# A four-block transformer kernel on one core: the order of address reads and row loads, and the placing of filler matmuls, around a routing plan

## The diff under test

The four addresses are no longer read ahead: each of the blocks 0 to 3 is issued right behind the read of its address, and the wait for the scatters stands behind the first read. The fillers ahead of PE's wait for the plan are 14 instead of 16, and those behind it 16 instead of 4. Nothing else differs.

```diff
-ROWS_FIRST = 4
...
             sp.wait_ge(plan_dve, PLAN)
-            first = [row_of(k) for k in range(ROWS_FIRST)]
-            sp.wait_ge(rows_scattered, 16 * B * NT)
-            for k, row in enumerate(first):
+            for k in range(4):
+                row = row_of(k)
+                if k == 0:
+                    sp.wait_ge(rows_scattered, 16 * B * NT)
                 load_row(k, row)
             for k in (4, 5):
                 load_row(k, row_of(k))
...
             pe.wait_ge(ew_loaded, 16)
-            keep_busy(16)
+            keep_busy(14)
             pe.wait_ge(plan_dve, PLAN)
             experts = {0: tile_expert(pe, 0), 1: tile_expert(pe, 1)}
-            keep_busy(4)
+            keep_busy(16)
             pe_turn(pe, 0)
             pe_up(pe, 0)
             pe_turn(pe, 1)
```

## The program it belongs to

```python
router_logits = x @ Wr
router_probs = softmax(router_logits)
expert_idx = argmax(router_probs)            # one expert per token
p_max = max(router_probs)
h = gelu(x @ W1[e] + b1[e])                  # D=128 -> F=512, for the chosen e
out = p_max * (h @ W2[e] + b2[e])            # back to 128
x = x + tanh(g_ffn[1]) * out
```

## Where the time went without the edit

| what | value |
|---|---|
| median of 3 runs | 304.97 us (303.2 to 308.83) |
| profiled execution, its own time | 305.4 us |
| its span, first to last instruction | 303.4 us |
| mean granted TensorE clock | 0.944 |
| PE busy | 245.3 us (81% of the span) |
| PEld busy | 140.2 us (46%) |
| DVE busy | 201.7 us (66%) |
| ACT busy | 157.4 us (52%) |
| POOL busy | 97.3 us (32%) |

### Profiler output for the unedited kernel

How to read it: one execution, slowest core, us unless ns; L and a number is a source line. 1 busy time by engine, 2 the same in 40 slices (tenths; PEclk the granted TensorE clock), 3 DMA queues, 4 the chain that set the end, 5 groups by cost and what they waited for, 6 DMA issues and landing times.

```text
span 303.4 us, 7276 instructions
## 1 busy us (share of the span) xinstructions
PE 245.3 (81%) x2653; PEld 140.2 (46%) x2656; DVE 201.7 (66%) x536; ACT 157.4 (52%) x367; POOL 97.3 (32%) x224
## 2 busy tenths in 40 slices
PE   2169677568389898989999999999899888389993
PEld 1025522433126333355544555454444443079993
DVE  4695348863367998788989997879782125326662
ACT  2115473365312876476755868766677413036661
POOL 4101332372215533142444345213221213004554
PEclk9999799977859999999999999999999999559999
DMA  4599832302920015041020310611202000666500
GB/s 109 149 226 295 223 102 87 91 3 64 236 39 2 1 42 160 0 81 30 15 77 20 81 40 22 197 40 43 59 3 70 11 11 9 175 200 161 169 25 9
DMA packets 29983, 25.61 MB, mean 84 GB/s; under 512 B 5428, under 2 KB 25067, under 8 KB 29949
## 3 DMA queue, kind: packets, MB, share of 16 engines
q1 hardware_dynamic: 18973, 17.14, 21.3%
q10 hardware_dynamic: 10240, 6.95, 8.8%
q0 software_dynamic: 736, 1.07, 1.1%
HBM read 14.82 MB, written 10.64 MB: 84 GB/s over the span
## 4 chain that ended last, share of the span: by engine, by line
PE 40%; DVE 23%; DMA 12%; ACT 7%; issue 6%; POOL 6%; SPq 5%; POOLq 0%; DVEq 0%; ACTq 0%
DMA qs<-q_parts 8%; PE psB L605 8%; PE psC L605 8%; DVE nmx L1501 7%; PE psA L605 6%; PE psX L610 4%; PE psD L610 3%; PE psG L605 3%; PE psG L610 2%; ACT pT L1176 2%; DMA k_parts<-k1p 2%; SPq L502 2%; DMA pT<-row_dram 1%; DVE ks L1641 1%; DVE nmx L1358 1%
## 5 line engine op out<-in xcount | busy, mean ns | idle before, releaser
L1501 DVE TENSOR_REDUCE nmx<-psB 128x1 f32<-128x512 f32 x128 | 82.5, 678 | 18.9 <-PE psB L605 18.2
L1176 ACT ACTIVATE pT<-psA 128x512 f32<-128x512 f32 x128 | 70.8, 598 | 13.0 <-PE psA L605 11.9
L605 PE MATMUL psB<-ks,qs 112*128 112x512 bf16 x128 | 46.4, 393 | 12.1 <-DMA qs<-q_parts 9.8
L605 PE MATMUL psA<-qs,ks 115*128 115x256 bf16 x256 | 44.4, 274 | 1.1 <-ACT pT L1176 0.7
L605 PE MATMUL psC<-pT,v_live 128*32 128x256 f32 x512 | 30.9, 381 | 0.3 <-ACT ou L1184 0.3
L605 PEld LDWEIGHTS psA<-qs,ks 115*128 115x128 bf16 x256 | 21.0, 97 | 20.4 <-ACT pT L1176 8.4
L605 PEld LDWEIGHTS psB<-ks,qs 112*128 112x128 bf16 x128 | 11.3, 97 | 33.1 <-DMA qs<-q_parts 12.5
L1948 POOL DMA_INDIRECT out_rows<-pT x15 | 14.8, 983 | 27.9 <-DVE pT L1625 26.4
L605 PEld LDWEIGHTS psC<-pT,v_live 128*32 128x32 f32 x512 | 15.5, 109 | 12.2 <-issue 3.4
L1218 ACT ACTIVATE pT<-psA,b_tiles 128x128 f32<-128x128 f32 x32 | 9.3, 368 | 18.6 <-PE psA L605 18.6
L605 PE MATMUL psG<-k1p,onesb 128*128 128x512 bf16 x49 | 14.1, 399 | 2.9 <-issue 2.9
(11 more groups left out here) (227 smaller groups left out, 479.5 us busy)
## 6 DMA issues: line engine op xcount, KB each, us to landing
row_dram<-blank ACTq DMA_DIRECT2D x13, 330.0 KB, 5.3
ks<-k_parts SPq DMA_DIRECT2D x16, 192.0 KB, 3.2
w1s<-in_L_ffn_W ACTq DMA_DIRECT2D x9, 256.0 KB, 3.2
k_parts<-k1p SPq DMA_DIRECT2D x4, 384.0 KB, 2.6
qs<-q_parts SPq DMA_DIRECT2D x16, 96.0 KB, 3.4
w1s<-in_L_ffn_W SPq DMA_DIRECT2D x6, 256.0 KB, 2.8
k_parts<-k1p SPq DMA_DIRECT2D x4, 256.0 KB, 2.9
pT<-row_dram SPq DMA_DIRECT2D x15, 66.0 KB, 3.0
```

The lines of the kernel that those rows point to most:

```text
L605: return nc.tensor.matmul(o, l, r, start=start, stop=stop, **k)
L1176: nc.scalar.activation(pT[:, o:o + 512], psA[:, (i % 2) * 512:(i % 2) * 512 + 512], ACT.Exp).then_inc(*probs.step(b, f"e{g}_{i}"))
L1501: nc.vector.tensor_reduce(nmx[:, col:col + 1], psB[:, (i % 2) * 512:(i % 2) * 512 + 512], AX_X, ALU.max, negate=True).then_inc(*maxima.ste ...
```

## Timing with the edit

The kernel now needs 1.0% less time.

| | before | after |
|---|---|---|
| median, 20 runs each | 306.02 us (302.68 to 311.43) | 302.43 us (300.0 to 306.77) |
| ratio after / before | | 0.9899, 95% interval 0.9868 to 0.993 |
| profiled execution, own time (span) | 305.4 us (303.4) | 302.5 us (300.5) |
| mean granted TensorE clock | 0.944 | 0.958 |

The change makes the kernel about 1.0% faster, some 3 us; the interval excludes no change, and it excludes a gain of 2%.

The account below looks back on a forecast made before the run. The bound was taken as the wait for the first row blocks plus about 6.7 us of PE work at half clock. Up 2 coming 3.35 us earlier took 305.4 to 302.05, forecast as 302.0, range 299.4 to 305.0.

Parts of the forecast that it names:

- Reads and issues on SP: SP behind the plan: first issue at 260.1 against 261.11, then every 1.09; block 0 gains 1.0 us, block 1 0.5.
- Fillers ahead of the plan: PE before the plan: 14 instead of 16 gain nothing; pause 3.16 instead of 2.71 us, clock counted as lost again.
- Fillers behind the plan: PE from 259.97: clock back after 4.1 us, 10 fillers slow and 6 at full clock, the last ending at 265.5.
- What is late next: PE behind the fillers: up 0 at 266.15 on a fast clock, up 2 at 269.6 instead of 272.94.
- the rival in which the clock is back about when the fillers end: PE's fillers all slow, ending at 266.7; up 2 at 270.8, gain 2.15, 303.2 us; chance 0.20.
- the rival with the rows as the bound: Clock never falls or returns within the first fillers; block 1 bounds up 0, gain 4.7, 300.7 us; chance 0.20.
- A wait of DVE for block 1 that ends after the fillers: Sign on DVE that the forecast is wrong and the rows are the bound; no size given.
- Sum: Up 2 comes 3.35 us earlier and the rest moves forward whole, giving 302.05 or 301.6; forecast 302.0.
- The slow rival: All 16 fillers on PE run slow without bringing the clock back, old course repeats 1.24 later: 306.6 us; chance 0.08.

Follow-up runs that it names:

- fillers alone: Against the kernel before: 14 fillers ahead of the plan and 16 behind, old order of row reads kept; 302.05 us, ratio 0.998.
- the change again: The change unaltered, run and profiled a second time, against the kernel before; 303.17 us, ratio 0.9914.
- 8 behind: Against the change: 8 fillers behind the plan instead of 16; 303.7 us, ratio to the kernel before 0.9932.
- rows alone: Against the change: fillers back to 16 ahead and 4 behind, new row order kept; 303.93 us, ratio to the kernel before 0.9976.
- 16 ahead: Against the change: 16 fillers ahead of the plan instead of 14; 302.41 us, ratio to the kernel before 0.9968.
- one stream: Against the change: 38 fillers ahead of turn 0, PE's plan wait and reads behind turn 1, DVE copies tile 0 first; 303.01 us, ratio to before 0.9897.

## Afterwards

### Why the prediction was right

The forecast was 302.0 us with a range of 299.4 to 305.0; measured were 302.43 and a ratio of 0.9899, where the sum's 3.35 of 305.4 was 1.1%. The path was the right one: the fillers behind the plan keep the slow clock off up 0 and up 1, in one of the two profiles PE pays with fillers that end late, and the rest moves forward. But the number is a middle between two courses that the kernel takes, and not a course that a profile showed; that the two average to it is in part luck.

- *Reads and issues on SP.* Right: first issue 1.53 after the plan (1.69 forecast), a pitch of 1.11 (1.09), block 1 there at 5.78 and 5.98, inside the range of 4.6 to 6.9. Taking its late end was too careful, and did not matter. The wait for the last scatter is there too: it landed at 259.62 in the second profile, an estimated 0.5 behind SP's first read (258.28 + the 0.81 of the earlier trace rows), for 0.6 to 0.8 forecast.
- *Fillers ahead of the plan.* Their price was right: they end at 256.24, ahead of the plan. The pause was 3.15 for 3.16. The step "I count it as lost again" was half right: lost in one execution, kept in the other.
- *Fillers behind the plan.* Here a term was mis-sized. I took 4.1 us from the resumption to the return of the clock, hence 10 slow fillers and an end 7.1 after the plan. It took 5.7 in the first profile, 14 were slow, and turn 0 came at 7.84; in the second none was slow. With no filler ahead it took 4.3 and 4.4, near the 4.1 (the clock is back at 267.50 and 263.78 there, by 0.75 of 267 to 268 and 0.61 of 263 to 264). The Trainium skill's rule ("TensorE: Matmul & The Clock Gate", Part 1), that the number of slow matmuls changes from run to run and should not be fitted, was the better guide: 14 and 0 in two executions of one kernel.
- *What is late next.* Up 2 was forecast at 269.59 - 258.41 = 11.2 after the plan by the chain. It was 12.14 and 10.23 by the timeline, 12.29 and 10.40 by the chain; the forecast lies between. The first is nearest to the rival in which the clock is back about when the fillers end, the second is the rival with the rows as the bound, whose 6.4 for up 0 was measured as 6.58. A wait of DVE for block 1 that ends after the fillers stood in the prediction as a sign that it is wrong, and the second profile shows it. From up 0 to up 2 the sum had 3.44, and both profiles took 3.65 (266.32 to 269.97, 264.86 to 268.51), because up 0 and up 1 held PE for 0.99 to 1.00 each and not for 0.89.
- *Sum.* That the rest moves forward whole was right: 1.89 a tile, no pause at a late block or W1. The stage of before also was one draw: 14.32 in the profile that I used and 13.15 in the other. Middle against middle the stage gains 2.5 us, less than the 3.35 of the sum; the runs say some 3, and two executions of each kernel can't settle the difference.
- *The slow rival* did not come. In none of the five profiles with 16 fillers behind the plan and some ahead of it was up 0 slow, nor in the two with none ahead.

What the runs don't show is how often each course is taken, and how the gain splits between the halves in time. The timelines say that the fast up blocks, 2 x (2.08 - 1.16) = 1.8 us, come with the fillers, and that the row order gives some 0.6 where block 1 ends the wait (6.58 against 7.17) and nothing where the fillers end last.

### What to carry to other kernels

In this kernel, fillers that bridge a wait belong in the last part of it, right up to the first real matmul: 28 ahead and 4 behind lost the clock, 14 ahead and 16 behind kept it in one profile and had it back in time in the other. Let them end when the data is there; past that, each slow one costs 0.43 us of the path, and an earlier load behind them is worth nothing. Where the clock can go either way over a pause, forecast both courses and weigh them, since two profiles of one kernel can be 2 us apart in one stage.

### What was not expected

- The same pause of 3.14 to 3.15 us kept the clock in three profiles (fillers alone, the change again, 8 behind) and lost it in one (the change); a pause of 2.71 lost it in one profile of the kernel before and kept it in the other.
- The clock can also fall when the pause is over. In rows alone it fell at 256.68, 0.80 after the fillers had begun at 255.88 (the stretch below, columns as in the earlier trace rows), and with 16 ahead at 261.14 (0.57 of 261 to 262), 0.76 after they had begun at 260.38.

```profile
256.00:257.00 1.00, 1.00 (x4) 0.20 (x2) 0.01 (x1) 0.00 (x0) 0.00 (x0) 0.84 0.36 115
```

- The part ahead of the plan, the same code in all kernels, ended between 254.32 (rows alone) and 263.10 us (one stream). That spread of 8.8 us is three times the gain, and helps to explain why medians of 6 to 12 runs separate so little here. It is there in full at POOL's first scatter (181.81 in rows alone, 190.62 in one stream); from there to the plan all profiles take 72.3 to 73.0. What brings it about ahead of that is open.
